# Scaling of the last MLP weight moved into the projection phase, constants and first loads of the recurrence phase reordered

## The diff under test

The projection phase gets a tile for w3 and one for s3. Its GpSimd program loads them while sequence 2 is at hand, multiplies them after the load of sequence 4 has been issued, and stores the products. The stream phase has no fold left. In its preamble the e rows and the first set of decay rows are issued ahead of the first block of v and b rows, and the other three sets behind it; the constants and the first inputs of the mix are issued in half step 8 of the first chunk. VectorE makes the mix's constants in half step 24 of that chunk. The cut diff below leaves out declarations of semaphores and the edits of counts that follow from these.

```diff
@@ projection, GpSimd
                 pool.dma_start(xT[:, s % 2], d["xT"][s]).then_inc(x_in[s % 2], 16)
+                if s == 2:
+                    for i, n in enumerate(("w3a", "w3b")):
+                        pool.dma_start(w3[:, i].rearrange("p k d -> p (k d)"), d["units"][UNITS.index(n)]
+                                       ).then_inc(w3_in, 16)
+                    pool.dma_start(s3[:], d["s3"]).then_inc(w3_in, 16)
+                if s == 4:
+                    pool.wait_ge(w3_in, 48)
+                    pool.tensor_tensor(w3[:].rearrange("p i k d -> p (i k) d"), w3[:].rearrange("p i k d -> p (i k) d"),
+                                       s3[:].unsqueeze(1).broadcast_to([P, KH, DIM]), ALU.mult).then_inc(folded, 1)
+                    pool.wait_ge(folded, FIRST + 1)
+                    for i in range(2):
+                        pool.dma_start(d["w3s"][i], w3[:, i].rearrange("p k d -> p (k d)")).then_inc(w3_out, 16)
+            pool.wait_ge(w3_out, 32)
...
+SET_AT = 24
...
@@ stream, SyncE: row_block
                 if 0 in lanes:
                     sp.wait_ge(x_ps, (j + 1) * (GROUPS * STEPS))
                     hold(sp, sp_passed)
-                    sp.wait_ge(e_ps, (j + 1) * (HALVES * STEPS))
-                    hold(sp, sp_passed)
-                    for hf in range(HALVES):
-                        sp.dma_start(drow[32 * hf:32 * hf + PARTS, buf], d["DTD_STEPS"][hf, j]
-                                     ).then_inc(in_e[buf], 16)
...
+            def step_rows(j, buf):
+
+                sp.wait_ge(e_ps, (j + 1) * (HALVES * STEPS))
+                hold(sp, sp_passed)
+                for hf in range(HALVES):
+                    sp.dma_start(drow[32 * hf:32 * hf + PARTS, buf], d["DTD_STEPS"][hf, j]
+                                 ).then_inc(in_e[buf], 16)
...
@@ stream, SyncE: body
                     if k >= 2 and r < 4 and not (last and j == ROW_BLOCKS):
+                        if r == 0:
+                            step_rows(c * ROW_BLOCKS + j, j % BUFS)
                         row_block(c * ROW_BLOCKS + j, j % BUFS, (2 * r, 2 * r + 1))
...
                     if m is None and k == 8:
-                        fold_out()
+                        for n in small:
+                            sp.dma_start(k_[n][:], d[n]).then_inc(k_in, 16)
+                        chunk_xT(0)
+                        chunk_x(0)
                     if m is None and k == 24:
-                        sp.wait_ge(w3_out, 32)
                         for i in range(WRING):
                             weights(0, SHORT[i], None)
...
@@ stream, SyncE: preamble
+            step_rows(0, 0)
+            dt_rows(0, 0)
             row_block(0, 0, range(BATCH))
-            for k in range(RING):
+            for k in range(1, RING):
                 dt_rows(k, k)
-            sp.dma_start(k_["s3"][:], d["s3"]).then_inc(s3_in, 16)
-            for i, n in enumerate(("w3a", "w3b")):
-                sp.dma_start(w[:, i], d["units"][UNITS.index(n)]).then_inc(s3_in, 16)
-            for n in small:
-                if n != "s3":
-                    sp.dma_start(k_[n][:], d[n]).then_inc(k_in, 16)
-            chunk_xT(0)
-            chunk_x(0)
             body(0, None, False)
...
@@ stream, GpSimd: preamble
-            pool.wait_ge(s3_in, 48)
-            for i in range(2):
-                pool.tensor_tensor(w[:, 2 + i].rearrange("p (k d) -> p k d", d=DIM),
-                                   w[:, i].rearrange("p (k d) -> p k d", d=DIM),
-                                   k_["s3"][:].unsqueeze(1).broadcast_to([P, KH // 2, DIM]), ALU.mult
-                                   ).then_inc(folded, 1)
...
@@ stream, VectorE
             dve.memset(h[:, 1], 0.0).then_inc(h_ok, GROUPS)
-            dve.memset(mask[:], 1.0).then_inc(set_ok, 1)
...
-            dve.wait_ge(k_in, 16 * (len(small) - 1))
-            dve.tensor_scalar(half_s2[:], k_["s2"][:], 0.5, None, ALU.mult).then_inc(set_ok, 1)
-            dve.tensor_scalar(half_nw[:], k_["norm_w"][:], 0.5, None, ALU.mult).then_inc(set_ok, 1)
-            dve.wait_ge(set_ok, 6)
+
+            def constants():
+
+                dve.memset(mask[:], 1.0).then_inc(set_ok, 1)
+                dve.memset(carry[:, 0], 1e-6).then_inc(set_ok, 1)
+                dve.memset(carry[:, 1], 0.0).then_inc(set_ok, 1)
+                dve.wait_ge(set_ok, 3)
+                dve.memset(mask[:, 0:RUNS - CHUNK:CHUNK + 1], 0.0).then_inc(set_ok, 1)
+                dve.wait_ge(k_in, 16 * len(small))
+                dve.tensor_scalar(half_s2[:], k_["s2"][:], 0.5, None, ALU.mult).then_inc(set_ok, 1)
+                dve.tensor_scalar(half_nw[:], k_["norm_w"][:], 0.5, None, ALU.mult).then_inc(set_ok, 1)
+                dve.wait_ge(set_ok, 6)
...
                     add(c, 2 * k + 1)
                     if m is not None:
                         mix(m, 2 * k + 1, attn)
+                    if m is None and k == SET_AT:
+                        constants()
```

More of the change, by code:

```diff
@@ L122, in project_phase @@
         part = sb("p_part", [P, 2, PARTS, TT, CUT], BF16)
+        w3 = sb("p_w3", [P, 2, KH // 2, DIM])
+        s3 = sb("p_s3", [P, DIM])
         wx_in = dma_sem("p_wx_in")
@@ L126, in project_phase @@
         x_in = [dma_sem(f"p_x_in{q}") for q in range(2)]
+        w3_in = dma_sem("p_w3_in")
+        w3_out = dma_sem("p_w3_out")
+        folded = sem("p_folded")
         pad0 = sem("p_pad0")
@@ L617, in stream_phase @@
         w = sb("m_w", [P, WRING, 1024])
-        small = {"s1": [P, KH], "s2": [P, KH], "sh1": [P, KH], "sh2": [P, KH], "s3": [P, DIM],
+        small = {"s1": [P, KH], "s2": [P, KH], "sh1": [P, KH], "sh2": [P, KH],
                  "norm_w": [P, KI], "ident": [P, P]}
@@ L675, in stream_phase @@
         const_ok = sem("m_const_ok")
-        s3_in = sem("m_s3_in")
-        folded = sem("m_folded")
-        w3_out = sem("m_w3_out")
         DMA_SEMS = "xT_in x_in out_dma".split()
@@ L810, in body @@
                         mix(m, k, SHORT if first else FULL, not first)
-            def fold_out():
-                sp.wait_ge(folded, 2)
-                for i in range(2):
-                    sp.dma_start(d["w3s"][i], w[:, 2 + i]).then_inc(w3_out, 16)
             for q in [sems[n] for n in sems if n not in DMA_SEMS]:
@@ L1187, in _ @@
             body(0, None, False)
-            pe.wait_ge(s3_in, 48)
-            pe.wait_ge(k_in, 16 * (len(small) - 1))
+            pe.wait_ge(k_in, 16 * len(small))
             body(1, 0, False)
@@ L1510, in _ @@
             body(0, None, False)
-            act.wait_ge(k_in, 16 * (len(small) - 1))
+            act.wait_ge(k_in, 16 * len(small))
             act.wait_ge(set_ok, 6)
```

## What the kernel has to compute

```python
def step(h, inp):                       # mixer: 512 sequential steps
    u_t, dt_t, B_t, C_t = inp
    dA = jnp.exp(dt_t[:, :, None] * A_mean)
    dB = dt_t[:, :, None] * B_t[:, None, :]
    h = dA * h + dB * u_t[:, :, None]   # state: 8 x 512 x 128
    y_t = jnp.einsum('bds,bs->bd', h, C_t)
    return (h, y_t)
...
def _tlin(x, w, s):
    return jnp.einsum('bsi,oi->bso', x, w) * s
h = jax.nn.silu(_tlin(x, w1_w, w1_s)) * _tlin(x, w2_w, w2_s)
h = jax.nn.gelu(_tlin(h, h1_w, h1_s), approximate=False)
h = jax.nn.gelu(_tlin(h, h2_w, h2_s), approximate=False)
return _tlin(h, w3_w, w3_s)             # w3 * s3 is folded once, ahead of its use
```

## The kernel as it stood

| | before |
|---|---|
| median of 3 runs | 5395.41 us (5382.38 to 5397.47) |
| time of the profiled execution | 5389.25 us |
| its span | 5387.5 us |
| busy PE / DVE / ACT / POOL | 4718.6 / 3855.4 / 3391.4 / 4011.9 us |
| mean granted TensorE clock | 0.888 |
| mean HBM traffic | 221 GB/s |

### One profiled run, no edit

How to read it: one execution, slowest core, us unless ns; L and a number is a source line. 1 busy time by engine, 2 the same in 40 slices (tenths; PEclk the granted TensorE clock), 3 DMA queues, 4 the chain that set the end, 5 groups by cost and what they waited for, 6 DMA issues and landing times. The chain is left out here.

```text
span 5387.5 us, 69474 instructions
## 1 busy us (share of the span) xinstructions
PE 4718.6 (88%) x21278; PEld 1827.4 (34%) x21278; DVE 3855.4 (72%) x4448; ACT 3391.4 (63%) x4022; POOL 4011.9 (74%) x2364
## 2 busy tenths in 40 slices
PE   8669998998999899989988998999899978569998
PEld 4301112223222222322222222222322334458886
DVE  6868888888988898879889987898898830500012
ACT  6646666777777877787777777777877643111112
POOL 0079998998999899989989998999899900243332
PEclk9855558998999999999999998999999989589999
DMA  3367766776777677767776776777677712245445
GB/s 112 123 212 262 246 239 227 272 263 235 253 249 271 237 256 254 270 220 251 261 263 232 264 261 243 247 261 266 242 252 265 257 51 63 77 166 179 176 176 184
DMA packets 316759, 1189.59 MB, mean 221 GB/s; under 512 B 77296, under 2 KB 115056, under 8 KB 305392
## 3 DMA queue, kind: packets, MB, share of 16 engines
q1 hardware_dynamic: 293456, 1070.18, 57.3%
q0 software_dynamic: 22944, 114.98, 6.1%
HBM read 1129.61 MB, written 89.19 MB: 226 GB/s over the span
## 5 line engine op out<-in xcount | busy, mean ns | idle before, releaser
L1612 POOL TENSOR_TENSOR s_h<-s_decay,s_h 128x768 f32<-128x768 f32 x2048 | 3708.8, 1852 | 282.8 <-ACT s_decay L1264 272.9
L1650 DVE TENSOR_TENSOR s_h<-s_h,bank 128x1024 f32<-128x1024 f32 x2048 | 2470.2, 1216 | 394.2 <-POOL s_h L1612 210.9
L1264 ACT ACTIVATE s_decay<-s_decay,s_a_neg 128x1536 f32<-128x1536 f32 x1024 | 1606.5, 1569 | 231.3 <-DMA s_decay<-dt_rows 229.8
L896 PE MATMUL bank<-s_h,s_cdiag 128*32 128x512 f32 x8192 | 1251.7, 687 | 10.8 <-ACT s_y L1276 10.7
L1269 ACT ACTIVATE bank<-bank,s_a_neg 128x512 f32<-128x512 f32 x1024 | 672.4, 657 | 637.3 <-PE bank L884 633.8
L870 PE MATMUL bank<-s_vrow,s_brow 9*128 9x512 bf16 x4096 | 844.6, 421 | 260.0 <-DVE s_h L1650 228.5
L870 PEld LDWEIGHTS bank<-s_vrow,s_brow 9*128 9x128 bf16 x4096 | 209.0, 92 | 1480.3 <-issue 1477.1
L1640 DVE TENSOR_TENSOR s_h<-bank,s_h 128x512 f32<-128x512 f32 x1024 | 699.8, 683 | 3.4 <-ACT bank L1269 3.1
L1008 PE MATMUL bank<-m_mb,m_w 128*128 128x512 f32 x1024 | 518.0, 635 | 1.4 <-ACT m_mb L1342 1.4
L994 PE MATMUL bank<-m_ma,m_w 128*128 128x512 f32 x1024 | 517.1, 634 | 0.0
L884 PE MATMUL bank<-s_drow,s_unit 3*128 3x512 bf16 x1024 | 432.2, 423 | 76.4 <-DMA s_drow<-dt_parts 46.9
(11 more groups left out here) (229 smaller groups left out, 4096.5 us busy)
## 6 DMA issues: line engine op xcount, KB each, us to landing
s_decay<-dt_rows SPq DMA_DIRECT2D x1024, 768.0 KB, 5.6
m_w<-in_units SPq DMA_DIRECT2D x210, 512.0 KB, 5.5
s_vrow<-v_parts SPq DMA_DIRECT2D x1024, 36.0 KB
slots<-in_fill SPq DMA_DIRECT2D x512, 64.5 KB, 4.5
s_brow<-b_parts SPq DMA_DIRECT2D x1024, 9.0 KB
v_parts<-p_part SPq DMA_DIRECT2D x24, 512.0 KB, 3.0
m_w<-w_scaled SPq DMA_DIRECT2D x16, 512.0 KB, 4.9
e_got<-expert_out SPq DMA_DIRECT2D x8, 1024.0 KB, 7.1
```

Of the source, the lines that this page charges most:

```text
L896: mm = pe.matmul(bank[q * 32:(q + 1) * 32, Y0], cdiag[:, hf * LANES + q, at * BLK:(at + 1) * BLK], h[:, t % 2, hf * LANES + q], start=(at ...
L1264: act.activation(decay[:, k % RING], decay[:, k % RING], ACT.Exp, scale=a_neg[:, 1:2]).then_inc(decay_ok, 1)
L1612: pool.tensor_tensor(h[:, t % 2, g * PAIR:(g + 1) * PAIR, DCOLS:], decay[:, k % RING, g % 2 * PAIR:(g % 2 + 1) * PAIR], h[:, (t + 1) % 2, ...
L1650: dve.tensor_tensor(h[:, t % 2, g * PAIR:(g + 1) * PAIR], h[:, t % 2, g * PAIR:(g + 1) * PAIR], bank[:, X0 + n % 2 * PAIR:X0 + (n % 2 + 1) ...
```

## Expected

The prediction took GpSimd to bound the kernel where the change acts. A gain of 14.5 us at the loop's start less 1 us given back took 5395.4 to 5382 us, range 5367 to 5395.

## Measured

Change in run time: -0.51%.

| | before | after |
|---|---|---|
| median, first measurement | 5395.41 us (5 runs, 5380.50 to 5397.47) | 5362.15 us (5 runs, 5359.71 to 5370.94) |
| ratio, 95% interval | 1 | 0.9949 [0.9931, 0.9968] |
| ratio, second measurement | 1 (29 runs, median 5389.79 us) | 0.9960 [0.9944, 0.9975] (6 runs, median 5371.40 us) |
| profiled execution, its span | 5389.25 us, 5387.5 us | 5370.94 us, 5369.1 us |

The change made the kernel faster by 0.3 to 0.7% in the first measurement, by 0.25 to 0.56% in the second. The after profile shown here is of the slowest of the first five executions, 8.8 us above their median.

What follows compares the result with a forecast made beforehand.

Steps and rivals of the forecast that it cites:

- GpSimd's third multiply of the loop: First chunk: starts near 305 to 306.6 us, before at 320.5, once half step 1's decay rows land and their exponential runs.
- the second set of decay rows: Loop start: issued behind the first block, near 298.9; waiting for its decay loses about 9 of 24 us again.
- This term, 14 to 15.5 us: Start of GpSimd's loop: gain from the third multiply starting earlier, taken as 14.5 us in the sum.
- the 1 us: Half step 8, first chunk: SyncE issues eight loads, one set of decay rows up to 4 us late; 1 us given back.
- The feared collapse of the ring of decay rows: First chunk: half step 8's megabyte and late rows break the ring, loop gain lost, projection slowed; 5400 us; slower 0.06.
- costs nothing there: Projection: the fold falls into GpSimd's idle time and adds no time there.
- The sum: Whole kernel: 14.5 us gained at the start less 1 us; 5395.4 becomes 5382 us.
- by the same amount: Recurrence and phases behind it: whatever lets GpSimd start its loop earlier moves them all equally.

## Afterwards

### Why the prediction was right in its mechanism, and what its sum left out

**Main cause.** The kernel is faster because GpSimd, which bounds the recurrence, starts its loop over the decays earlier and gets through the first of the eight chunks 13.2 us earlier: in the traces chunk 1, the second one, begins at 760.0 us instead of 773.2. That the gain hangs on this start is shown by two runs. The changed kernel with GpSimd held by 34 us of memsets, so that its loop began where it began before (317 us), took 0.9999 [0.9984, 1.0014] of the time before, with every other part of the change still in it. Held for 60 us more, it took 1.0119 [1.0099, 1.0138], 64 us, for a chunk 1 that began 62.4 us later than before. The start makes up 13.5 us of the 22 to 27 us measured; where the rest comes from is not shown.

**The start.** The prediction put GpSimd's third multiply of the loop near 305 to 306.6 us where before it came at 320.5, and named the second set of decay rows, still issued behind the first block of rows, as what gives part of the gain back. The trace has it at 305.44, behind a stall of 7.24 us (predicted about 9). This term, 14 to 15.5 us, was right: 15.1.

**What half step 8 gives back.** The prediction allowed 1 us for the loads of the constants that SyncE now issues in half step 8, inside the first chunk. There GpSimd waits 2.6 us for decays beside the start's own waits, where it waited 0.4 before: 2.2 us more. 15.1 less 2.2 is 12.9, near the 13.2 us by which chunk 1 begins earlier. But not all of the 2.2 us is owed to those loads: the wait right behind them is 0.71 us, and with the constants loaded ahead of the loop again GpSimd still waited 1.7 us beside the start. So the 1 us was about right. The feared collapse of the ring of decay rows did not come.

**The projection.** The prediction said that the fold, the product of w3 and s3, costs nothing there. VectorE was in fact held: a tensor_scalar that took 0.54 us took 3.26 us while GpSimd multiplied w3 by s3. It was hidden: VectorE's next copy, which had waited 2.68 us for TensorE, no longer waited. The recurrence phase began at 279.61 us, against 279.35.

**Parts.** Counted from the start of the recurrence phase, chunk 1 began at 493.9 us before and at 480.4 after. With the fold moved alone it was 485.0, so the fold gives 8.9 of 13.5 us. With the order of the first loads undone it was 482.8: the order is worth 2.4 us. With the constants and the mix's first loads put back ahead of the loop it was 483.3: moving them is worth 2.9 us. Early decay rows have little use while VectorE's constants still hold up GpSimd's fifth multiply (4.51 us of wait), and the reverse.

**The size.** The sum was 14.5 less 1, 13.5 us; measured were 27 us [17, 37] and, again, 22 us [13, 30] (the ratios times 5390). The first median of 5362 us lies below the range's 5367, the second, 5371 us, inside it. The step that fell short is the sentence that an earlier start moves the phases behind it "by the same amount". The two held kernels agree with it within about 8 and 10 us, and chunk 1 began earlier by just the sum, but the whole kernel gained 8 to 14 us more than that. In the pair of traces chunk 1 itself was 8.3 us shorter after the change. TensorE, at 1.2 GHz through the whole first chunk, there rose to 2.4 GHz in time for 12 of the first 16 matmuls of the mix, before for 8; that this made the 8.3 us is likely, but argued and not shown.

**Two forms of chunk 1.** Over eight traces chunk 1 had a long form (493.8 to 494.9 us, with a clock of 0.72 to 0.73 in its first 30 us) and a short one (483.9 to 487.8 us, 0.76 to 0.78). The kernel held to the start of before has the short form, so the earlier start does not make it. The split follows another part of the change without exception. The five traces of kernels that issue the first set of decay rows ahead of the first block of rows are short: the changed kernel twice, the one with the constants loaded ahead of the loop again, and both held ones. The three that issue it behind that block are long: the kernel before, the one with only the fold moved, and the changed one with this order undone. So the form may come from the order of the first loads; no run took that order into the kernel before, and how it would act 460 us later is not known. The Trainium skill, "TensorE: Matmul & The Clock Gate", section "What's actually happening", says that the chip's watch over TensorE's activity runs free and is not reset when a kernel starts, so that the point at which the clock rises differs between runs. No run here shows this to be the cause: the one kernel traced twice, the changed one, had the short form both times.

**Open.** The three kernels whose chunk 1 began, counted from the start of the phase, 2.4 to 4.6 us later than the changed kernel's took 0.9973 [0.9962, 0.9985] (only the fold moved), 0.9980 [0.9965, 0.9996] (the order undone) and 0.9985 [0.9970, 0.9999] (the constants put back); the changed kernel's 0.9949 and 0.9960 are lower by more than those us explain (5 us are 0.0009). Its intervals overlap with those of the first two, and only the second one reaches the third. The start alone fits these three and both held kernels, but gives 0.9975 for the changed kernel, outside the first interval [0.9931, 0.9968] and at the end of the second [0.9944, 0.9975]. If the short form counted in full, some 8 us, the changed kernel would come out near 0.996, as measured, but the one with the constants put back near 0.9965, below its interval, and the one held to the start of before near 0.9985, at the end of its own. The traces do not decide it: from the start of chunk 1 to the end of the span the changed kernel's two took 4609.1 and 4619.4 us, the one of before 4614.3, and all eight lie between 4597.7 and 4621.5. Both traces of the changed kernel are of the slowest execution of their measurement, 9 and 10 us above the median, so what makes its usual execution faster stands in neither. The 8 to 14 us stay open.

### What to carry to other kernels

When one engine bounds a long loop, follow what its first few steps wait for, not only the first: an early first load gains nothing past the second one that is still late, and removing one of two waits in front of the loop shows the other (8.9 us with the fold alone, 13.5 with all). Read what a change of 0.2 to 0.3% does to its stage from the stage's start in the trace (480.4 and 480.3 us into the phase in the changed kernel's two traces), and not from a handful of whole times: executions of one kernel lay up to 50 us apart (5364.78 to 5415.18). What the rest of the kernel makes of it needs many whole times: here single traces could not tell. Holding the engine on purpose by a known time is a cheap way to show that a start is worth what it seems.

### What the runs showed of the hardware

GpSimd's multiply stopped a VectorE instruction. The timeline of the projection, before and then after:

```profile
55.74 0.54 DVE L370 TENSOR_SCALAR p_conv<-p_xpad,p_cw,p_cb 128x512 f32<-128x512 f32 x1
```

```profile
55.31 4.54 POOL L220 TENSOR_TENSOR p_w<-p_w,p_s 128x2048 f32<-128x2048 f32 x1
56.88 3.26 DVE L388 TENSOR_SCALAR p_conv<-p_xpad,p_cw,p_cb 128x512 f32<-128x512 f32 x1
```

The tensor_scalar began 1.57 us into the fold and ended at 60.14, 0.29 us behind the fold's end (55.31 + 4.54 = 59.85). In all seven traces with the fold in the projection it took 3.26 to 3.28 us. The Trainium skill, "SBUF — State Buffer", section "Who interferes with whom", says that VectorE and GpSimd share a pair of ports that one instruction holds to its end, and that tensor_scalar is among those that can ask for it; this trace agrees, with 3.26 us against 0.54.

TensorE counted as busy does not mean a fast clock: in chunk 0 its matmul rows fill 432.50 of 456.30 us, and the granted clock is 0.50, 1.2 GHz, throughout. All 1651 of them are matmuls on 3 or 9 rows of the array or with 32 columns, and the clock rose only in chunk 1, when the mix's matmuls of 128 by 128 had joined them.
